# Storing the running sums of a graph layer and gathering the crossing rows, in place of collecting them on VectorE

## The diff under test

`cap` and its two additions per pair go. Each pair of `acc` is stored to a DRAM table, R1 in layer 1 and R2 in layer 2. After the loop GpSimd gathers from the table the one row per partition at which the crossing segment ends (`edge_i`), or leaves zeros. `acc` has three slots, so the sum of a pair now also waits for the store of the pair three earlier. The store is issued by SyncE, the gather by GpSimd.

```diff
+    R1 = dram("R1", [EDGES, D], F32)
+    R2 = dram("R2", [EDGES, D], F32)
...
-            cap = t_("cap", [P, D])
+            rgot = t_("rgot", [P, 2, D])
...
+                    def store_r(G_):
+                        sp.wait_ge(acc_made, G_ + 1)
+                        sp.dma_start(r_rows[:, 2 * G_:2 * G_ + 2, :], acc[:, G_ % 3, :, :]).then_inc(r_out[G_ % 3], 16)
+
+                    def store_q(G_):
+                        sp.wait_ge(acc2_made, G_ + 1)
+                        sp.dma_start(q_rows[:, 2 * G_:2 * G_ + 2, :], acc[:, G_ % 3, :, :]).then_inc(q_out[G_ % 3], 16)
...
-                    staged(PAIRS, (store_f2, 12), (store_h, 6), (load_f, 0))
+                    staged(PAIRS, (store_f2, 12), (store_h, 6), (store_r, 4), (load_f, 0))
...
-                    for G_ in range(PAIRS):
+                    for G_ in range(PAIRS + 2):
+                        if G_ >= 2:
+                            store_q(G_ - 2)
+                        if G_ >= PAIRS:
+                            continue
                         load_hx(G_)
...
+                    def fetch_sums(table, out_of, k):
+                        if k == 0:
+                            pool.wait_ge(rgot_zero, 1)
+                        for s in range(3):
+                            pool.wait_ge(out_of[s], 16 * len(range(s, PAIRS, 3)))
+                        pool.sem_inc(apart, 1)
+                        pool.indirect_dma_start(out=rgot[:, k, :], out_offset=None, in_=table,
+                                                in_offset=bass.IndirectOffsetOnAxis(ap=edge_i[:, 0:1], axis=0),
+                                                bounds_check=EDGES - 1, oob_is_err=False).then_inc(rgot_in, 16)
+
+                    fetch_sums(R1, r_out, 0)
                     pool.wait_ge(hfix_made, 1)
...
                         write_row(t)
                         t += 1
+                    fetch_sums(R2, q_out, 1)
                     pool.wait_ge(xf_made, 1)
...
-                    def add_even(G_):
+                    def add_even(G_, out_of):
                         t, a = 2 * G_, G_ % 3
+                        if G_ >= 3:
+                            dve.wait_ge(out_of[a], 16 * (G_ // 3))
                         dve.scalar_tensor_tensor(acc[:, a, 0, :], acc[:, (G_ - 1) % 3, 1, :], cont[:, t:t + 1], val[:, G_ % 2, 0, :],
                                                  ALU.mult, ALU.add)
-                        dve.scalar_tensor_tensor(cap[:, :], val[:, G_ % 2, 0, :], headf[:, t:t + 1], cap[:, :], ALU.mult, ALU.add)
 
                     def add_odd(G_, made):
                         t, a = 2 * G_ + 1, G_ % 3
-                        dve.scalar_tensor_tensor(cap[:, :], val[:, G_ % 2, 1, :], headf[:, t:t + 1], cap[:, :], ALU.mult, ALU.add)
...
                     dve.wait_ge(c_made, 1)
-                    dve.tensor_tensor(rfix[:, :], C_ps[:, 0:D], cap[:, :], ALU.add).then_inc(rfix_made, 1)
+                    dve.wait_ge(rgot_in, 16)
+                    dve.tensor_tensor(rfix[:, :], C_ps[:, 0:D], rgot[:, 0, :], ALU.add).then_inc(rfix_made, 1)
...
-                    dve.memset(cap[:, :], 0.0)
-                    dve.memset(acc[:, 2, 1, :], 0.0)
...
                     dve.wait_ge(c2_made, 1)
-                    dve.tensor_tensor(rfix[:, :], C_ps[:, 0:D], cap[:, :], ALU.add)
+                    dve.wait_ge(rgot_in, 32)
+                    dve.tensor_tensor(rfix[:, :], C_ps[:, 0:D], rgot[:, 1, :], ALU.add)
```

More of the change, by code:

```diff
@@ L747, in build @@
             (w_in, w_hi, w_lo) = ([sm(f"{n}{s}") for s in range(2)] for n in ("w_in", "w_hi", "w_lo"))
+            rgot_zero, rgot_in = sm("rgot_zero"), sm("rgot_in")
+            r_out = [sm(f"r_out{s}") for s in range(3)]
+            q_out = [sm(f"q_out{s}") for s in range(3)]
             r2_ready, f2_even, mw1e_in, mw1e_hi, hi_made, lo_made, fix_low = (sm(n) for n in (
@@ L752, in build @@
             h1_rows = H1.rearrange("(p t) w -> p t w", t=TILES)
+            r_rows = R1.rearrange("(p t) w -> p t w", t=TILES)
+            q_rows = R2.rearrange("(p t) w -> p t w", t=TILES)
             f2_rows = F2[0:EDGES, :].rearrange("(p t) w -> p t w", t=TILES)
@@ L912, in _ @@
                     dve.memset(acc[:, :, :, :], 0.0)
-                    dve.memset(cap[:, :], 0.0)
+                    dve.memset(rgot[:, :, :], 0.0).then_inc(rgot_zero, 1)
                     dve.memset(mw1e_full[:, :], 0.0).then_inc(mw1e_zero, 1)
@@ L1058, in weigh @@
                         last.then_inc(made, 1)
-                    def add_even(G_):
+                    def add_even(G_, out_of):
                         t, a = 2 * G_, G_ % 3
+                        if G_ >= 3:
+                            dve.wait_ge(out_of[a], 16 * (G_ // 3))
                         dve.scalar_tensor_tensor(acc[:, a, 0, :], acc[:, (G_ - 1) % 3, 1, :], cont[:, t:t + 1], val[:, G_ % 2, 0, :],
                                                  ALU.mult, ALU.add)
-                        dve.scalar_tensor_tensor(cap[:, :], val[:, G_ % 2, 0, :], headf[:, t:t + 1], cap[:, :], ALU.mult, ALU.add)
                     def add_odd(G_, made):
                         t, a = 2 * G_ + 1, G_ % 3
-                        dve.scalar_tensor_tensor(cap[:, :], val[:, G_ % 2, 1, :], headf[:, t:t + 1], cap[:, :], ALU.mult, ALU.add)
                         dve.scalar_tensor_tensor(acc[:, a, 1, :], acc[:, a, 0, :], cont[:, t:t + 1], val[:, G_ % 2, 1, :],
                                                  ALU.mult, ALU.add).then_inc(made, 1)
-                    headf = firstf
                     def elu(G_):
@@ L1097, in _ @@
                         if 1 <= T <= PAIRS:
-                            add_even(T - 1)
+                            add_even(T - 1, r_out)
                         if 3 <= T < PAIRS + 3:
@@ L1204, in _ @@
                         if 1 <= T <= PAIRS:
-                            add_even(T - 1)
+                            add_even(T - 1, q_out)
                         if 3 <= T < PAIRS + 3:
```

## The computation

```python
def gat_conv(h, src, dst, W, al, ar, residual):
    feat = (h @ W).reshape(N, H, D)          # H = 4 heads, D = 64
    ...
    a = ex / denom[dst]                      # softmax over the edges of one dst
    msg = feat[src] * a[:, :, None]
    rst = jax.ops.segment_sum(msg, dst, num_segments=N)
    if residual:
        rst = rst + h.reshape(N, H, D)
    return jax.nn.elu(rst).reshape(N, H * D)

h = gat_conv(features, src, dst, W1, al1, ar1, residual=False)
h = gat_conv(h, src, dst, W2, al2, ar2, residual=True)
...
x = x + message_layer(relu(layernorm(x)), src, dst, edge_attr_16, ...)
```

## Baseline

| what | value |
|---|---|
| time, median of 3 runs | 3375.14 us (3368.45 to 3392.01) |
| profiled execution, its own time | 3376.35 us |
| its span in the trace | 3374.6 us |
| DVE busy, share of the span | 2581.3 us, 76% |
| PE busy, share of the span | 2673.2 us, 79% |
| POOL busy, share of the span | 1555.1 us, 46% |
| PE share of the chain that ended last | 40% |
| `cap` additions of layers 1 and 2, first to last start | 608.7 to 1285.3 us |
| message phase's first load | 1308.18 us |

### Its profile

The page is one execution under the profiler, slowest core; times in us unless marked ns, Lnnn a source line. Parts: engine busy times, 40 slices in busy tenths (PEclk is TensorE's granted clock), DMA queues, the critical chain, the costliest instruction groups (busy, mean ns, idle before and its releaser), DMA issues. The chain is left out here.

```text
span 3374.6 us, 58534 instructions
## 1 busy us (share of the span) xinstructions
PE 2673.2 (79%) x18015; PEld 2326.7 (69%) x18015; DVE 2581.3 (76%) x7197; ACT 1578.4 (47%) x3357; POOL 1555.1 (46%) x1490
## 2 busy tenths in 40 slices
PE   6667665355860002999999989999999999999999
PEld 2556554354430002999999979999999999999998
DVE  8555556887997785666666648888888898888887
ACT  1544543354432222444444435555555555555554
POOL 3555554730777735332332214444444444444443
PEclk7877888689985555999999989999999999999999
DMA  3666663464953442222222213333233333323332
GB/s 71 235 212 224 228 211 93 122 185 148 121 61 113 153 146 87 73 80 76 76 87 78 76 66 93 92 93 96 93 91 91 91 93 96 92 91 91 95 94 65
DMA packets 304796, 378.05 MB, mean 112 GB/s; under 512 B 100598, under 2 KB 242138, under 8 KB 303398
## 3 DMA queue, kind: packets, MB, share of 16 engines
q1 hardware_dynamic: 230870, 250.81, 24.1%
q0 software_dynamic: 73808, 125.88, 14.5%
HBM read 314.89 MB, written 194.32 MB: 151 GB/s over the span
## 5 line engine op out<-in xcount | busy, mean ns | idle before, releaser
L1789 POOL DMA_INDIRECT u_gb<-GS,u_idx x391 | 393.4, 1006 | 776.3 <-ACT u_gb L1879 709.6
L1926 PE MATMUL u_U_ps<-low,u_hT_hi 128*128 128x512 f32 x1564 | 428.9, 396 | 0.0
L1947 PE MATMUL u_O_ps<-low,u_uT_hi 128*128 128x256 f32 x3128 | 428.7, 279 | 0.0
L1510 POOL DMA_INDIRECT m_xin<-Xfull,m_idx x196 | 199.8, 1019 | 422.1 <-ACT m_xn L1631 358.8
L1947 PEld LDWEIGHTS u_O_ps<-low,u_uT_hi 128*128 128x128 f32 x3128 | 393.2, 188 | 0.0
L1899 ACT ACTIVATE u_xn<-u_xt,u_nmr,u_rstd 128x256 f32<-128x256 f32 x391 | 214.1, 595 | 333.9 <-DVE u_nmr L1829 331.6
L1926 PEld LDWEIGHTS u_U_ps<-low,u_hT_hi 128*128 128x128 f32 x1564 | 294.5, 188 | 72.0
L1847 DVE SCALAR_TENSOR_TENSOR u_uT_lo<-u_uT_ps,u_uT_hi 128x512 fp32r<-128x512 f32 x391 | 251.9, 686 | 88.5 <-ACT u_uT_hi L1905 84.9
L1905 ACT ACTIVATE u_uT_hi<-u_uT_ps 128x512 fp32r<-128x512 f32 x391 | 212.4, 595 | 153.8 <-PE u_uT_ps L1937 148.4
L1879 ACT ACTIVATE u_gb<-ub1r 128x512 f32<-128x512 f32 x391 | 225.5, 624 | 95.1 <-DVE u_ua L1859 84.8
L1926 PE MATMUL u_U_ps<-low,u_hT_lo 128*128 128x512 f32 x782 | 263.8, 418 | 2.5 <-DVE u_hT_lo L1841 2.5
(11 more groups left out here) (371 smaller groups left out, 7099.9 us busy)
## 6 DMA issues: line engine op xcount, KB each, us to landing
Xfull<-in_x SPq DMA_DIRECT2D x20, 2500.0 KB, 11.0
u_xt<-Xfull SPq DMA_DIRECT2D x195, 256.0 KB
out_dram<-u_ot SPq DMA_DIRECT2D x195, 256.0 KB, 2.8
GS<-m_gs SPq DMA_DIRECT2D x49, 512.0 KB, 4.4
F<-b_high SPq DMA_DIRECT2D x49, 260.0 KB, 3.6
b_fring<-by_dst SPq DMA_DIRECT2D x49, 256.0 KB, 3.3
H<-b_h SPq DMA_DIRECT2D x49, 256.0 KB, 2.0
b_fring<-H SPq DMA_DIRECT2D x49, 256.0 KB, 2.7
```

Source lines behind the costliest of these rows:

```text
L1510: pool.indirect_dma_start(out=xin[:, s, j, q, :], out_offset=None, in_=Xfull, in_offset=bass.IndirectOffsetOnAxis(ap=idx[:, s, j, q:q + 1] ...
L1789: pool.indirect_dma_start(out=gb[:, s, j, :], out_offset=None, in_=GS, in_offset=bass.IndirectOffsetOnAxis(ap=idx[:, s, j:j + 1], axis=0), ...
L1926: mm = pe.matmul(U_ps[j][:, :], hT[h_part][:, k, j * P:(j + 1) * P], uw1[w_part][:, k, :], start=((w_part, h_part) == PARTS[0] and k == 0) ...
L1947: mm = pe.matmul(O_ps[:, j * D:(j + 1) * D], uT[u_part][:, j, m, :], uw2[w_part][:, m, :], start=((w_part, u_part) == PARTS[0] and m == 0) ...
```

## On the chip

New time over old: 0.9861, so faster.

| kernel | time, median | ratio to before, 95% interval |
|---|---|---|
| before, 4 runs | 3376.09 us | |
| with the change, 4 runs | 3331.92 us | 0.9861 (0.9822 to 0.9900) |

The change saves 44 us of the medians, and the profiled executions differ by 42.8 us (3374.6 and 3331.8 us span). Forecast were 17 us. The first fence has lines of the page after: the engines' busy time, and three of its DMA issues.

What follows compares the result with a forecast made beforehand. Layer 1 was taken as bound by VectorE with a ring close behind, layer 2 by GpSimd, then VectorE with ScalarE in weight steps: 3375 - 8 - 16 + 7 = 3358 us, range 3340 to 3378.

Steps and rivals of the forecast that it cites:

- The gather of layer 2's sums: End of layer 2: R2's gather behind GpSimd's last scattered writes puts issue, landing and fix in series, adding 7 us.
- Layer 1's gather: After layer 1's pairs: the gather of the stored sums was claimed to hide in the loop's tail.
- The ring of VectorE's low part, TensorE's products and ScalarE's copy: Layer 1: stands behind VectorE's 3.86 us a pair; alone takes 3.65 us, so a full-clock pair gains 0.2 us, not 0.8.
- The strongest rival: Layer 1: 256 KB more a pair, DMA at 0.93; late stores make pairs 4.7 us, about 3410 us; slower by over 1%: 0.07.
- at the half clock between 630 and 725 us the ring is slower and gains nothing: Layer 1, 630 to 725 us: the ring at half clock was claimed to be slower, so removing the additions gains nothing there.
- the 8 us for layer 1: Layer 1's loop: 0.2 us a pair at full clock, nothing at half clock, with the first pairs 8 us saved.
- 16 us for layer 2: Layer 2 after about 1165 us: 20 pairs paced by VectorE, 0.80 us each, 16 us saved.
- some 20 pairs: Layer 2 after about 1165 us: pairs where VectorE, with ScalarE in the 12 weight steps, sets the pace.
- The price: Both layer loops: two additions fewer on VectorE, starts 0.40 us apart, so 0.80 us a pair, 78 us at most.
- GpSimd was taken to set the pace up to 1165 us: Layer 2 up to about 1165 us: GpSimd is full and VectorE waits for it, so no gain.

## Review

### Why the prediction was wrong

Forecast were 3358 us (3340 to 3378) and "within 1%"; measured were 3331.92 us, ratio 0.9861, 44 us less. The main cause of the gain is that VectorE lost two additions a pair in both layers: with the additions left out and neither stores nor gathers the kernel took 3324.28 us (0.9860 of its before), and with stores and gathers kept but the additions put back it took 3383.05 us (1.0022 of its before). Of the saving, 24.7 us lie in layer 1's loop and 22.1 us in layer 2's; 6.5 us were given back at the end.

**What held.** The gather of layer 2's sums, issued behind GpSimd's last scattered write, was put at 7 us and took 6.5 (18.3 us before and 24.8 us after, from layer 2's last pair to the next phase's first load). Layer 1's gather shows no cost: from the end of layer 1's loop to layer 2's first pair it took 209.3 to 211.5 us in the kernels with it, 210.2 us without additions, stores and gathers and 212.1 us before. The ring of VectorE's low part, TensorE's products and ScalarE's copy (the low part is the transposed features less ScalarE's rounded copy) was read off the loop's tail as 3.65 us a pair, and layer 1's pairs came to just that at full clock; one of the two additions put back there, 20 us of VectorE work, left the pair at 3.65 us. The strongest rival, late stores of the sums that hold VectorE back through a DMA share of about 0.93, didn't come: the share rose to between 0.86 and 0.91 from 650 to 780 us, and the stores of the sums landed there in 2.9 us (median). The other stores did land later (those of the features after ELU in 4.0 us against 2.0 before), but without additions, stores and gathers the pairs took the same 3.65 us.

**The step that failed: "at the half clock between 630 and 725 us the ring is slower and gains nothing", and with it the 8 us for layer 1.** It had two faults. The stretch wasn't at the half clock: the windows from 650 to 725 us show 0.73 to 0.80 on average, which is six falls to 0.5 with 1.0 between them; the pairs between the slow ones ran at 4.03 to 4.26 us for the most part, at VectorE's pace, and they could gain. And it took the granted clock for something given from outside, while it follows what TensorE gets to do. Before, TensorE waited for VectorE, the clock kept falling, and after each fall a pair took 4.89 to 5.29 us. With the additions gone TensorE's work comes every 3.65 us, and the clock stays at 1.00 from 630 us to the loop's end. Layer 1's 24.7 us are made up so (us between ELU starts of the pairs, counted from 0):

```
pairs     before   after   saved
 0 to 6     25.4    21.0     4.5   products hardly begun, VectorE paces: 0.75 us a pair
 6 to 26    89.0    73.0    16.0   8.5 of it the clock, 7.5 the pace 4.03 -> 3.65 us
26 to 45    74.1    69.3     4.8   full clock in both: 3.90 -> 3.65 us
45 to 48     9.9    10.5    -0.5
```

The 8.5 us are measured: in the kernel before, with six spare transposes a pair for TensorE, the clock held and those twenty pairs took 80.6 us. They say what the clock costs in such a trace; the time of that kernel was 3373.02 us, ratio 1.0005 (0.9994 to 1.0016), so the clock's share in a usual execution isn't shown. That pace and clock both rest on VectorE's additions is shown: put back into the changed kernel, with its stores and gathers, they bring back 199.0 us for the loop and a clock of 0.73.

The Trainium skill, page "TensorE: Matmul & The Clock Gate", Part 1, has the rule that bears on this step: the clock gate follows how busy TensorE has lately been, "the default state is throttled, and activity releases the throttle". The traces agree: 0.73 to 0.80 with TensorE held back, 1.00 with the same work at 3.65 us a pair or with spare work at 4.03. The step between is a small one: at 3.90 us a pair, once GpSimd's gathers had ended, the clock of the kernel before held at 1.00 too.

**The second step, mis-sized: 16 us for layer 2, from "some 20 pairs" that VectorE paces.** The price, 0.80 us a pair, was right (7.01 to 6.22 us in the weight steps, 4.40 to 3.61 us in the others). The number was not. GpSimd was taken to set the pace up to 1165 us, since it looked full that far in the windows of before (after the stretch and its length come PE, PEld, DVE, ACT and POOL, each busy us and records, then the granted clock, the DMA share and GB/s; POOL is GpSimd):

```profile
1140.00:1160.00 20.00, 0.00 (x0) 0.00 (x0) 13.11 (x28) 5.59 (x10) 15.74 (x15) 0.50 0.56 178
1160.00:1180.00 20.00, 0.00 (x0) 0.00 (x0) 14.65 (x30) 4.48 (x8) 10.16 (x10) 0.50 0.53 166
```

But VectorE had set the pace from the 23rd pair, at 1149 us, on, and the last 26 distances gave 18.9 us (140.4 to 121.5). The 22 before them, put at nothing, gave another 3.2 us. A busy share in a window didn't tell who waited; the distances of pairs do, since from there on they lock at 4.40 us, or 7.01 us in the steps with a weight split.

The savings as forecast and as measured in the traces: layer 1 8 and 24.7, layer 2 16 and 22.1, the end -7 and -6.5 us.

### What to carry to other kernels

Before a stretch at a low granted clock is counted as a loss that stays, ask who keeps TensorE waiting there: an operation taken off that engine can be worth the clock's gain besides the pace's, here in the trace 0.42 us a pair besides 0.38 us (over twenty pairs; the timed runs don't settle the clock's part). Read the ring behind the pacing engine from a stretch in which that engine idles, such as a loop's tail: it gave the new pace (3.65 us) to the hundredth, and with it that half of the additions could have stayed in layer 1 for 2.3 us. And judge a pipelined loop by the distance of one operation's starts pair by pair; windows of busy time put a border between two regimes 16 us too late.

### What the runs showed of the hardware that wasn't expected

GpSimd's scattered writes are themselves slower beside a busier VectorE. The group of scattered rows (`by_src`) between 1040 and 1120 us, count, busy us and mean ns of one: first before, then after.

```profile
L860 POOL DMA_INDIRECT by_src<-f_pay,b_place x28 | 30.8, 1099 | 8.5 <-issue 8.2 <-DVE b_h L1193 0.3
```

```profile
L890 POOL DMA_INDIRECT by_src<-f_pay,b_place x30 | 29.9, 997 | 9.1 <-issue 8.5 <-DVE b_h L1221 0.6
```

In the five profiles with the additions in layer 2 the mean is 1099 to 1152 ns, in the three without 997 to 1004 ns, with the stores and without them. Between the two layers' loops, where no kernel has additions, the same writes took 1011 to 1047 ns in all eight. GpSimd's other scattered writes, those of layer 2's results, don't separate so between the fourth and the 23rd pair (1080 to 1223 ns with, 1100 to 1129 ns without). An estimate: some 40 such rows at 0.1 us are 4 us of the GpSimd-paced part of layer 2, about the 3.2 us that it got shorter. That it is this and not another wait wasn't isolated. The Trainium skill, page "SBUF — State Buffer", section "SBUF: two separate sides", says that VectorE and GpSimd share one port pair, held for a whole instruction by an operation of VectorE with two SBUF inputs against one of GpSimd that reads SBUF. The additions have two inputs in SBUF, and the rows of `by_src` agree in direction; no run here tells the port from another cause. It goes the other way round too: VectorE's small copy into `er` took 0.30 us in each pair while GpSimd gathered and 0.16 us after the last gather, in the kernel before with six spare transposes a pair for TensorE.

DMA ran at 0.98 of its engines and 309 GB/s in one window of the run with one addition back, and the loop's pairs stayed at 3.65 us.
